# State 1's decay product on VectorE behind the scan, and the router's small tiles in PSUM

### What does this kernel compute?

```python
delta = softplus(dt @ dt_proj_w.T + dt_proj_b)
h[t] = exp(delta[t] * A) * h[t-1] + delta[t] * B[t] * u[t]      # per channel, 16 states
y = (h * C).sum(states) + u * D
x = x + ga * ((y * silu(res)) @ out_proj_w.T)
h2 = layernorm(x) * (1 + cb) + sb
scores = sigmoid(h2 @ router_w.T);  s = scores + bias
group = sum of the top 2 of each of 4 groups of s;  keep the top 2 groups
top 4 of the kept experts -> weights = scores / sum * 2.5
out = x + gb * (sum_e weight_e * down_e(silu(gate_e h2) * up_e h2) + shared(h2))
```

### Which lines change?

The products p0 and p1 go from GpSimd to VectorE, behind hz. The router's small tiles lie partly in PSUM (bank 5), with some results written twice, once there and once in SBUF, so that an operation finds one operand in each: 28 steps in place of 24. The pairwise maxima and minima of 8 elements become reductions. The check's tiles go to bank 4. The first down projection into bank 5 waits until the router has read its tiles. The order of `raw` among the router's pieces, of the check's pieces, of the last `raw` and the routed sum, and of the first weighings on ScalarE changes.

```diff
-WEIGHED_BEHIND = {5: (1,), 6: (2, 3), 7: (4,)}
+WEIGHED_BEHIND = {4: (1,), 5: (2,), 6: (3,), 7: (4,)}
+ROUTER_STEPS = 28
+ROUTER_READ = 22
 ALL_PE = ["xc", "var", "in0", "conv1", "res", "pre", "rows"]
...
         ps_acc, ps_down = bank[4][:, 0:SUB * DM + DM], [bank[k] for k in DOWN_BANK]
-        ps_check = bank[1]
+        ps_check = bank[4]
+        ps_rt = bank[5][:, 0:8 * SUB * EXPERTS].rearrange("p (k n) -> p k n", n=SUB * EXPERTS)
+        ps_seg = bank[4][:, 4:4 + TILES * NW].rearrange("p (m w) -> p m w", w=NW)
+        ps_decayed = bank[4][:, 32:32 + TILES * NS].rearrange("p (m n) -> p m n", n=NS)
...
                 def project_down(t, q):
                     pe.wait_ge(raw_ready, t * PAIRS + q + 1)
-                    if q == 1 and t == 0:
-                        pe.wait_ge(bound_read, 1)
+                    if q == 1:
+                        pe.wait_ge(router, t * ROUTER_STEPS + ROUTER_READ)
                     if DOWN < q <= DOWN + WEIGHED:
                         pe.wait_ge(weighed_ready, t * WEIGHED + q - DOWN)
...
@@ -586,12 +590,11 @@
                     unrouted_sum(t)
                     for q in range(3, PAIRS):
                         gate_up(t, q)
+                        if q == PAIRS - 1 and t == 0:
+                            pe.wait_ge(check_dve, CHECK_STEPS)
+                            mm(ps_check[0:1, 0:1], bound[:, 16:17], ones[:, 0:1]).then_inc(check_pe, 1)
                         project_down(t, q - 2)
                     for q in range(PAIRS - 2, PAIRS):
-                        if q == PAIRS - 1 and t == 0:
-                            pe.wait_ge(check_dve, CHECK_STEPS)
-                            pe.wait_ge(sg_ready, PAIRS - 1)
-                            mm(ps_check[0:1, 0:1], bound[:, 16:17], ones[:, 0:1]).then_inc(check_pe, 1)
                         project_down(t, q)
...
                     dve_wait("uC")
                     G.tensor_mul(zuC[:], uC[:], z[:]).then_inc(front_pool.step("zuC"), 1)
-                    dve_wait("t_direct")
-                    for m in range(TILES):
-                        act_wait(f"a_one{m}")
-                        G.tensor_mul(p_one[:, m], a_one[:, m], delta[:, m, BEFORE_OWN]).then_inc(front_pool.step(f"p{m}"), 1)
                 def low_weights():
...
@@ -988,21 +987,15 @@
                 def bound_state(check):
-                    big_d, prod = bound[:, 12:14], bound[:, 14:16]
+                    big_d, prod = ps_bound[:, 32:34], ps_bound[:, 34:36]
+                    pe_wait("bound_state")
+                    dve.wait_ge(bound_dve, 2)
+                    check.step(V.scalar_tensor_tensor(big_d, ps_bound[:, 2:4], LN2_UP, bound[:, 8:10], ALU.add, ALU.add))
+                    check.step(V.tensor_reduce(bound[:, 1:2], ps_bound[:, 8:8 + NS], AX.X, ALU.max))
                     check.settle()
                     check(V.tensor_tensor(prod, big_d, bound[:, 2:4], ALU.mult))
-                    check(V.tensor_scalar(prod, prod, bound[:, 1:2], 4.0, ALU.mult, ALU.mult))
+                    check(V.scalar_tensor_tensor(prod, prod, 4.0, bound[:, 1:2].broadcast_to([P, 2]), ALU.mult, ALU.mult))
                     V.tensor_scalar(bound[:, 10:12], prod, 1.0, None, ALU.max).then_inc(bound_dve, 1)
-                def bound_read_out(check):
-                    pe_wait("bound_state")
-                    dve.wait_ge(bound_dve, 2)
-                    check.step(V.scalar_tensor_tensor(bound[:, 12:14], ps_bound[:, 2:4], LN2_UP, bound[:, 8:10], ALU.add, ALU.add))
-                    check.n += 1
-                    V.tensor_reduce(bound[:, 1:2], ps_bound[:, 8:8 + NS], AX.X, ALU.max).then_inc(check_dve, 1)
-                    check.settle()
-                    dve.sem_inc(bound_read, 1)
...
@@ -1017,20 +1010,23 @@
                 def check_decays(link):
                     dve.wait_ge(bound_dve, 3)
-                    need, need_behind = bound[:, 18:20], bound[:, 24:26]
+                    link.settle()
+                    dve.wait_ge(unrouted_ready, 1)
+                    need, need_behind, decayed = bound[:, 18:20], bound[:, 24:26], ps_decayed
                     link.step(V.tensor_scalar(need, bound[:, 10:12].bitcast(I32), -LN2_UP / 2 ** 23, LN2_UP * (127 - LOG2_GAP) - LN_SMALLEST,
                                               ALU.mult, ALU.add))
+                    link.step(V.tensor_copy(ps_seg, seg[:]))
                     link.settle()
                     link.step(V.tensor_scalar(need_behind, need, live, None, ALU.mult))
                     for w, states in enumerate((slice(0, 1), slice(1, PRODUCTS), slice(PRODUCTS, NS))):
-                        link.step(V.tensor_tensor(decayed[:, :, states], A_neg[:, :, states],
-                                                  seg[:, :, w:w + 1].broadcast_to([P, TILES, states.stop - states.start]), ALU.mult))
+                        link.step(V.tensor_tensor(ps_decayed[:, :, states], A_neg[:, :, states],
+                                                  ps_seg[:, :, w:w + 1].broadcast_to([P, TILES, states.stop - states.start]), ALU.mult))
                     link.settle()
                     for limit, states in ((need_behind, slice(0, 1)), (need, slice(1, NS))):
-                        link.step(V.tensor_tensor(decayed[:, :, states], decayed[:, :, states],
+                        link.step(V.tensor_tensor(ps_decayed[:, :, states], ps_decayed[:, :, states],
                                                   limit.unsqueeze(2).broadcast_to([P, TILES, states.stop - states.start]), ALU.is_le))
                     link.settle()
-                    link(V.tensor_reduce(bound[:, 17:18], decayed[:].rearrange("p m n -> p (m n)"), AX.X, ALU.min))
+                    link(V.tensor_reduce(bound[:, 17:18], ps_decayed.rearrange("p m n -> p (m n)"), AX.X, ALU.min))
...
                         own_wait(f"scan{m}")
                         V.tensor_mul(hz[:, m], h_zero[:, m, LENGTH[FAR]:], zC[:, m]).then_inc(front_dve.step(f"hz{m}"), 1)
+                    for m in range(TILES):
+                        act_wait(f"a_one{m}")
+                        V.tensor_mul(p_one[:, m], a_one[:, m], delta[:, m, BEFORE_OWN]).then_inc(front_dve.step(f"p{m}"), 1)
                     pool_wait("zuC")
                     for m in range(TILES):
-                        pool_wait(f"p{m}")
+                        own_wait(f"p{m}")
                         V.tensor_mul(t_one[:, m], p_one[:, m], zuC[:, m]).then_inc(front_dve.step(f"t_one{m}"), 1)
                     pool_wait("gates")
                     V.reciprocal(inv_gb, gb_bounded).then_inc(front_dve.step("inv_gb"), 1)
+                    bound_state(check)
                     check_pairs(check)
-                    check_own(check)
-                    bound_read_out(check)
                 class Router:
                     def __init__(self, t):
-                        self.n = t * ROUTER_STEPS
+                        self.n, self.second = t * ROUTER_STEPS, t == 1
                     def step(self, ins):
...
-                den, biased, masked, rank = (by_expert(k) for k in range(4))
+                den, rank = by_expert(0), by_expert(3)
+                in_ps = {name: ps_rt[:, k] for k, name in enumerate(("biased", "hi2", "lo2", "few", "gpair", "m4"))}
+                r_bias_ps, grank_ps = ps_rt[:, 6, 0:EXPERTS], ps_rt[:, 7, 0:SG]
+                top1, mid1, low1, gs = (in_ps["few"][:, k * SG:(k + 1) * SG] for k in range(4))
+                low1_sb, mid_sb, gs_sb, gm1 = (rt[:, 7, k * SG:(k + 1) * SG] for k in range(4))
                 grank = rt[:, 5, 0:SG]
-                four = rt[:, 1].rearrange("p (g b a) -> p g b a", a=2, b=2)
...
+                    dve.wait_ge(mid_dve.sem, mid_dve.done("xs", t))
+                    dve.wait_ge(mid_act.sem, mid_act.done("h_hi", t))
+                    V.scalar_tensor_tensor(h2_lo[:], xs[:], sb_, h2_hi[:], ALU.add, ALU.subtract).then_inc(mid_dve.step("h_lo"), 1)
                 def route_scores(t):
                     steps = Router(t)
                     dve.wait_ge(mid_act.sem, mid_act.done("explog", t))
+                    steps.step(V.tensor_copy(r_bias_ps, r_bias))
                     steps.link(V.tensor_scalar(den, den, 1.0, None, ALU.add))
                     steps.link(V.reciprocal(score[:], den))
-                    steps.link(V.tensor_tensor(biased, score[:], r_bias.unsqueeze(1).broadcast_to([P, SUB, EXPERTS]), ALU.add))
-                    steps.step(V.tensor_tensor(hi2, four[:, :, :, 0], four[:, :, :, 1], ALU.max))
-                    steps.step(V.tensor_tensor(lo2, four[:, :, :, 0], four[:, :, :, 1], ALU.min))
+                    for biased in (in_ps["biased"], rt[:, 1]):
+                        steps.step(V.tensor_tensor(by_sub(biased), score[:], r_bias_ps.unsqueeze(1).broadcast_to([P, SUB, EXPERTS]), ALU.add))
+                    steps.settle()
+                    first, second = two_pairs(in_ps["biased"])[:, :, :, 0], two_pairs(rt[:, 1])[:, :, :, 1]
```

(104 more changed lines are left out.)

2 lines of the change are left out of this document (removed).

### What does the profiler show before the change?

How to read it: one execution, slowest core, us unless ns; L and a number is a source line. 1 busy time by engine, 2 the same in 40 slices (tenths; PEclk the granted TensorE clock), 3 DMA queues, 4 the chain that set the end, 5 groups by cost and what they waited for, 6 DMA issues and landing times.

```text
span 72.2 us, 1399 instructions; the slowest of 8 cores (70.6 to 72.2 us)
## 1 busy us (share of the span) xinstructions
PE 62.0 (86%) x370; PEld 50.0 (69%) x370; DVE 51.3 (71%) x130; ACT 37.8 (52%) x78; POOL 29.3 (41%) x43
## 2 busy tenths in 40 slices
PE   2999999999999999999989999999899599846000
PEld 1345968886777597986864899989798599735000
DVE  0002398881489998999982589987996898989800
ACT  0605796649877966999045695051132998100000
POOL 3300000000847940097499999920001978910000
PEclk9999999999999999999999999999999999999985
DMA  0692499999997000000000000000000000000030
GB/s 0 178 171 91 121 133 284 278 276 322 327 312 279 31 0 0 0 0 0 0 5 0 0 0 9 0 0 0 0 0 5 0 9 0 0 0 0 0 86 9
DMA packets 1947, 5.28 MB, mean 73 GB/s; under 512 B 336, under 2 KB 1104, under 8 KB 1552
## 3 DMA queue, kind: packets, MB, share of 16 engines
q1 hardware_dynamic: 1504, 4.89, 24.4%
q10 hardware_dynamic: 432, 0.26, 1.6%
HBM read 5.02 MB, written 0.13 MB: 71 GB/s over the span
## 4 chain that ended last, share of the span: by engine, by line
PE 61%; DVE 16%; issue 13%; ACT 3%; DVEq 1%; ACTq 0%
PE bank L339 61%; DVE out_sb L1287 3%; DVE rt L1198 1%; DVE rt L1207 1%; DVE rt L1206 1%; DVE unrouted L1287 1%; ACT weighed L783 1%; DVE pair L1241 1%; DVE rt L1245 1%; ACT work L808 1%; DVE work L1268 1%; DVE rt L1205 1%; DVE unrouted L1293 1%; ACT sq L789 1%; DVEq L1171 0%
## 5 line engine op out<-in xcount | busy, mean ns | idle before, releaser
L339 PE MATMUL bank<-w_down,work 128*128 128x128 f32 x72 | 9.9, 280 | 2.9 <-DVE out_sb L1287 1.4
L339 PEld LDWEIGHTS bank<-w_down,work 128*128 128x128 f32 x72 | 8.7, 191 | 3.6 <-issue 3.6
L339 PE MATMUL bank<-warm 128*128 128x512 bf16 x32 | 9.9, 447 | 1.4 <-DVE warm L1086 1.4
L808 ACT ACTIVATE work<-bank 128x512 f32<-128x512 f32 x9 | 5.4, 610 | 7.4 <-PE bank L339 5.2
L339 PEld LDWEIGHTS bank<-warm 128*128 128x128 bf16 x32 | 3.5, 115 | 5.4 <-issue 3.5
L923 POOL TENSOR_TENSOR w_gate_lo<-w_gate,w_gate_hi 128x384 fp32r<-128x384 f32 x6 | 6.3, 1055 | 1.5 <-DVE scale L1155 1.5
L905 POOL TENSOR_SCALAR A_neg<-A_pos 128x32 f32<-128x32 f32 x1 | 0.3, 293 | 15.7 <-ACT A_pos L746 15.7
L923 POOL TENSOR_TENSOR w_up_lo<-w_up,w_up_hi 128x384 fp32r<-128x384 f32 x6 | 6.2, 1034 | 0.0
L1268 DVE TENSOR_TENSOR work<-work,bank 128x512 f32<-128x512 f32 x9 | 6.1, 680 | 0.0
L783 ACT ACTIVATE weighed<-bank,combs 128x128 f32<-128x128 f32 x16 | 4.6, 426 | 2.0 <-DVE combs L1262 2.0
L932 POOL TENSOR_TENSOR w_down<-w_down,unrouted 128x256 f32<-128x256 f32 x3 | 2.1, 725 | 8.3 <-DVE combs L1262 8.3
(11 more groups left out here) (197 smaller groups left out, 159.1 us busy)
## 6 DMA issues: line engine op xcount, KB each, us to landing
w_gate<-w_gate_in SPq DMA_DIRECT2D x1, 1152.0 KB, 9.2
w_up<-w_up_in SPq DMA_DIRECT2D x1, 1152.0 KB, 12.7
w_down<-w_down_in SPq DMA_DIRECT2D x1, 1152.0 KB, 15.6
lates<-lates_in SPq DMA_DIRECT2D x1, 272.0 KB, 5.2
setup<-setup_in SPq DMA_DIRECT2D x1, 263.0 KB, 4.0
w_mod<-w_mod_in SPq DMA_DIRECT2D x1, 256.0 KB, 3.1
projs<-projs_in SPq DMA_DIRECT2D x1, 144.0 KB, 2.8
x_sb<-x ACTq DMA_DIRECT2D x1, 128.0 KB, 3.0
```

Source lines behind the costliest of these rows:

```text
L339: return nc.tensor.matmul(out, lhsT, rhs, start=start, stop=stop)
L808: A(sg[:, q % SG_RING], ps_g[q % 2][:], ACT.Silu).then_inc(sg_ready, 1)
```

### How long did it take before?

| | before |
|---|---|
| time, median of 3 (lowest to highest) | 73.35 us (73.02 to 73.61) |
| profiled execution: its own time | 73.71 us |
| profiled execution: span of the slowest core | 72.2 us |
| spans of the 8 cores | 70.6 to 72.2 us |
| mean granted TensorE clock, per core | 0.968 to 0.987 |
| PE busy | 62.0 us (86%) |
| DVE (VectorE) busy | 51.3 us (71%) |
| ACT (ScalarE) busy | 37.8 us (52%) |
| POOL (GpSimd) busy | 29.3 us (41%) |

### Faster or slower?

New time over old: 0.9637, so faster.

| | before | changed |
|---|---|---|
| time, median (lowest to highest), 10 runs each | 73.65 us (73.02 to 74.69) | 70.83 us (70.64 to 71.08) |
| ratio, 95% interval | | 0.9637 (0.961 to 0.9664) |
| profiled execution: its own time, span | 73.71, 72.2 us | 70.99, 69.4 us |
| PE, DVE, ACT, POOL busy | 62.0, 51.3, 37.8, 29.3 us | 62.1, 46.2, 37.9, 26.4 us |

2.8 us faster.

What follows compares the result with a forecast made beforehand. TensorE's matmuls were taken to bound up to 36.15 us, mostly VectorE's router chain from 41 to 55 us. Gains of 1.2 us (matmul gaps) and 1.3 us (VectorE), less 0.15 us, gave 71.0 us, range 70.1 to 72.2.

Steps and rivals of the forecast that it cites:

- The main cause: Router: small operations with both operands in SBUF are slow beside GpSimd, some 3.5 us; PSUM operands take most of it away.
- two waits of 0.95 and 1.45 us: TensorE's wait for the weighing, forecast removed (0.95 us), and its last wait (1.45 us), forecast shortened.
- the wait for bank 5: First down projection must wait for the router's rank operation in that bank, near 48.3 us: at most 0.3 us.
- p at 0.0 us: Beside the scan: two more products cost VectorE 0.74 us, t_one stays ready near 35 us, TensorE busy until then: 0.0 us.
- about cancel: VectorE's 0.74 us for the products against a scan that GpSimd no longer runs beside: t_one stays near 35 us.
- The state bounds ahead of the second norm: State bounds now lie before the second norm: a cost of 0.15 us.
- The check's shorter operations: The end: the check's operations, also slow beside GpSimd, shrink by about 1 us.
- 1.2 us of gaps: Summed gain from matmul gaps on TensorE: 1.2 us.
- 1.3 us of VectorE: Summed gain in VectorE time ahead of the final additions: 1.3 us.
- the four added operations: Router: four added operations and their waits give back 0.8 us.

### Why was the prediction right, and where it was not?

It gave 71.0 us (70.1 to 72.2), and 70.83 us was measured. The mechanism that it named is the main cause. That the number came out so close is in part luck: one gain, that of the early flag, was not seen at all, and with the flag late again the changed kernel takes 72.34 us, just beyond the range.

**The main cause was named and is shown.** VectorE's small router operations with two operands in SBUF waited for GpSimd's weight subtractions of 1 us, and one operand in PSUM frees them. With the router's second tiles, those that the change puts into PSUM, back in SBUF the kernel takes 73.84 us, 3.0 us more than changed. With them in SBUF and GpSimd's subtractions cut short, it takes 70.08 us, and the 16-element operation 0.17 us in place of 1.02. The prediction had combs, the experts' weights that the router hands over, 2.8 us earlier; counted from xs, VectorE's first operation of the second norm, it was 3.0 us on the slowest core and 2.1 us on the five cores where the kernel before met GpSimd more luckily. Some 0.6 us of that is not the memory: one product of a pair now stands behind combs and not ahead of it, which the prediction's sum did not count. The Trainium skill, "SBUF — State Buffer", section "Who interferes with whom", says that a VectorE instruction with two SBUF inputs and a GpSimd instruction that reads SBUF contend for a shared pair of ports, and that whoever issues first has it for the whole instruction. By that rule a waiting operation ends just behind an instruction of GpSimd, and the trace of the kernel with its second tiles in SBUF agrees: 44.58, 45.54 and 46.49 us against 44.54, 45.51 and 46.46 us.

**How it reaches the end was only half right.** The prediction let the gain run from combs to ScalarE's weighing to TensorE. In the changed kernel TensorE has no wait for combs at all, and none behind the first down projection into PSUM bank 5. Its two waits of 0.95 and 1.45 us are gone whole, where the prediction took 1.2 us off them; but that projection starts 0.5 us later (10.13 us behind xs, 9.61 before). The last addition ends 17.3 to 17.5 us behind its start in every kernel with the new order and without a fall of the clock (27.53 less 10.13 us, and with p on GpSimd 26.87 less 9.46 us). So what sets the end is when that projection can start. From there the chain runs over TensorE to 58.4 us, then ScalarE's weighings, GpSimd's sums, for which VectorE waits 0.30 us, and VectorE's last twelve additions of 3.19 us. What combs gained beyond the last addition's gain (3.0 us against 2.14 us) became idle time of VectorE.

**The addition of 1 and the wait for bank 5 are one loss, not two.** The prediction put the wait of TensorE for the router's last reading of bank 5 at 0.3 us at most; it is 0.60 us, on the path. But it is the echo of the router's one addition still in SBUF, which takes 0.86 us in place of 0.19: with that addition in PSUM too, the wait is gone, the projection starts 9.45 us behind xs, and the kernel takes 70.15 us, 0.7 us less.

**p at 0.0 us**, the product of state 1 moved from GpSimd to VectorE, was right in its own stage (the second norm starts 8.18 us behind the scan and 8.21 us before) and wrong for the kernel: with p back on GpSimd it takes 70.12 us, 0.7 us less. It is the same 0.7 us. With p on VectorE its product t_one is done 0.3 us sooner, GpSimd's row of subtractions, which waits for it, starts sooner, and the addition of 1 then meets the start of a subtraction. The step that failed is that p's cost to VectorE and a scan freed of GpSimd "about cancel": it weighed VectorE's and TensorE's times, and not when GpSimd starts next.

**The store was not seen.** Between 0.8 and 1.5 us of the gain has nothing to do with router or p. The change writes the check's flag 5 us earlier. All engines branch on it, and behind the branch their instruction queues fetch blocks of instructions, which before lay around the store of the output. In the kernel before, with nothing done but to write the flag 2.0 us earlier, the time is 72.82 us against 73.75 us. In the changed kernel with the flag late the time is 72.34 us, and the wait for the store on the slowest core is 2.6 us in place of 1.0 us. The Trainium skill, "Runtime: NRT & Kernel Launch", section "Instruction fetch mechanics", says that a taken branch whose target lies outside the two pages of instructions at hand forces a DMA fetch; the trace agrees with four such transfers, which come behind the flag's write wherever that stands. That the early flag shortens the store's wait is shown by the two runs; that the fetches are what slows the store, and by what means, was not tried apart from the flag.

**The state bounds ahead of the second norm** were put at 0.15 us and cost nothing: VectorE still waits 0.75 us for ScalarE there. **The check's shorter operations** were counted as gain; VectorE now waits for silu and matmuls in that stretch, so they are not on the path of the changed kernel. What they were worth before was not run.

**The sum.** The forecast 2.5 us were 1.2 us of gaps and 1.3 us of VectorE. Measured on the slowest cores: 2.14 us up to the last addition, 1.4 us behind it, less 0.8 us of a later start of that core, 2.8 us of span in all. In steps that were run: the early flag takes 0.9 us off the kernel before (72.82 us); all the rest of the change but the PSUM tiles, that is the new order, the four added operations, the reductions and p's place together, adds 1.0 us (73.84 us); the PSUM tiles take off 3.0 us (70.83 us). The parts of the middle step were not run alone. So all that the prediction counted gave about 2 us and not 2.35, 0.7 us being lost by the addition of 1, and the store's gain, which it did not count, made up for it.

### What carries over to other kernels?

Where a short VectorE operation takes a time that has nothing to do with its size, set its end beside GpSimd's instructions: if they end together, give it a PSUM operand, and do so for the single-input operations too: the one left over cost 0.7 us here. A change that merely shifts another engine's row of instructions by 0.3 us cost 0.7 us elsewhere in this way; look at several cores before you trust one core's timeline, since their meetings differ. Write the flag of a run-time branch as early as its data allow, so that the fetches behind the branch are over before the store: 0.9 us here.

### What did the runs show of the hardware that was not expected?

- A single-input addition of a constant on 32 float32 elements, SBUF to SBUF, waits for GpSimd as two-input operations do: 0.86 us, 0.19 us with both ends in PSUM.
- The cores of one execution fall into different meetings of VectorE's and GpSimd's instructions. In the kernel before, combs lies 15.7 us behind xs on five cores and 16.6 us on three; in the changed kernel with all router tiles in SBUF 15.5 us on five and 16.2 to 16.5 us on three; with every slow one in PSUM 12.93 us on all eight.
- Instruction fetches near the store of 128 KB go with a wait of 1.6 to 2.6 us for it over the cores of two kernels, against 0.8 to 1.4 us in the two kernels with the flag early.
- In the kernel with its tiles in SBUF and no wait for bank 5, TensorE was idle for 2.3 to 2.6 us on seven cores. On three of them the granted clock fell from 2.4 to 1.2 GHz behind it, on four not; the eighth was idle for 1.4 us and its clock did not fall.
